# A graph layer's edge loop: second map three pairs ahead, half-array first maps, one-hot rows made early, and a product in two instructions

## What was changed

- `lens` holds two quads, one in partitions 0 and up and one in partitions 64 and up, and `wfc1` stands in both halves. `first_maps` makes the first maps of two quads together, once in two quads, as four products of 64 rows and 256 columns in turn between the halves. Lengths are loaded four quads ahead.
- The second map is made three pairs ahead of the tile sums (two before).
- The one-hot rows of a pair are made at the end of the pair before.
- VectorE's product of 512 columns is two of 256 columns, after the product with `gv`.
- The word of a quad is read ahead of it in all three engines (`fetch`), and ScalarE's window steps are counted in a register.

```diff
+HALF = P // 2
-        lens = sb("lens", [P, BQ, QT * P])
+        lens = sb("lens", [P, QT * P])
...
-                sp.dma_start(lens[0:NBAS, s, :], len_T[:, bass.ds(q * QT * P, QT * P)]).then_inc(len_loaded[s], 16)
+                sp.dma_start(lens[HALF * s:HALF * s + NBAS, :], len_T[:, bass.ds(q * QT * P, QT * P)]
+                             ).then_inc(len_loaded[s], 16)
...
-                        load_len((s + 3) % BQ, g * LQ + (s + 3))
+                        load_len(s % BQ, g * LQ + (s + 4))
...
-            act.dma_start(wfc1[0:NBAS, 0:H], w["W_fc1"]).then_inc(fc_loaded, 16)
+            for k in range(2):
+                act.dma_start(wfc1[HALF * k:HALF * k + NBAS, 0:H], w["W_fc1"]).then_inc(fc_loaded, 16)
...
                 with eng.Fori(0, BODIES) as g:
                     for s in range(BQ):
-                        eng.reg_load(word, row[0:1, bass.ds(g * BQ + (table * QUADS + s), 1)])
-                        quad(s, g, eng.snap(word), enter, window)
+
+                        def fetch():
+                            eng.reg_load(words[(s + 1) % BQ],
+                                         row[0:1, bass.ds(g * BQ + (table * QUADS + s + 1), 1)])
+
+                        quad(s, g, eng.snap(words[s]), enter, window, fetch)
...
# ScalarE
                 scale(s, 0)
+                fetch()
                 scale(s, 1)
                 silu(s)
+                if s == 0:
+                    act.reg_add(late, late, count)
+                    count = act.snap(late)
                 with act.If(count > 0):
                     with act.Fori(0, count):
                         advance(enter)
                     act.nop()
-
-            quads(act, 1, quad, advance)
+                if s == 0:
+                    act.reg_mov(late, 0)
+
+            quads(act, 1, quad, lambda enter: act.reg_mov(late, 1))
...
# VectorE
+            def make_hot(n, cols):
+                return nc.vector.tensor_tensor(hot[:, n], iota_f[:].unsqueeze(1).to_broadcast([P, 2, P]),
+                                               rel[:, cols].unsqueeze(2).to_broadcast([P, 2, P]), ALU.is_equal)
+
             def pair(s, h, g, round_):
                 n = s * 2 + h
-                take(dve, prod_free)
-                nc.vector.tensor_tensor(hot[:, n], iota_f[:].unsqueeze(1).to_broadcast([P, 2, P]),
-                                        rel[:, bass.ds(g * BT + n * 2, 2)].unsqueeze(2).to_broadcast([P, 2, P]),
-                                        ALU.is_equal).then_inc(wts_free, 1)
                 for j in range(2):
                     dve.wait_ge(gathered[n * 2 + j], round_)
                 take(dve, wts_ready)
                 gv = G[:, n, :, S:D].rearrange("p j (c u) -> p j c u", c=3)
                 nc.vector.tensor_tensor(dot[:, h], gv, wts[:, n, :, 1:4, S:MID], ALU.mult).then_inc(dot_done, 1)
-                op = nc.vector.tensor_tensor(prod[:, n, :, :, 0:S], wts[:, n, :, :, 0:S],
-                                             G[:, n, :, 0:S].unsqueeze(2).to_broadcast([P, 2, 4, S]), ALU.mult)
+                op = nc.vector.tensor_tensor(prod[:, n, :, 1:4, S:MID], gv,
+                                             wts[:, n, :, 0:1, S:MID].to_broadcast([P, 2, 3, V]), ALU.mult)
                 if h:
                     op.then_inc(idx_free, 1)
-                nc.vector.tensor_tensor(prod[:, n, :, 1:4, S:MID], gv,
-                                        wts[:, n, :, 0:1, S:MID].to_broadcast([P, 2, 3, V]), ALU.mult
-                                        ).then_inc(g_free, 1)
+                for j in range(2):
+                    op = nc.vector.tensor_tensor(prod[:, n, j, :, 0:S], wts[:, n, j, :, 0:S],
+                                                 G[:, n, j, 0:S].unsqueeze(1).to_broadcast([P, 4, S]), ALU.mult)
+                op.then_inc(g_free, 1)
                 take(dve, dot_done)
                 nc.vector.tensor_reduce(prod[:, n, :, 0, S:MID], dot[:, h].rearrange("p j c u -> p j u c"),
                                         AX.X, ALU.add).then_inc(prod_ready, 1)
+                take(dve, prod_free)
+                make_hot((n + 1) % BP, bass.ds(g * BT + (n * 2 + 2), 2)).then_inc(wts_free, 1)
...
# TensorE
+            def map_part(s, a, z):
+                h = HALF * s
+                return nc.tensor.matmul(bank_a[s][:, a:z], wfc1[h:h + HALF, :], lens[h:h + HALF, a:z],
+                                        start=True, stop=True, skip_group_check=True)
...
-                nc.tensor.matmul(bank_a[s][:], wfc1[:], lens[:, s, :], start=True, stop=True).then_inc(pre_ready, 1)
+                map_part(s, 0, QT * P).then_inc(pre_ready, 1)
+
+            def first_maps():
+                take(pe, len_loaded[1], 16)
+                take(pe, len_loaded[0], 16)
+                for a in range(0, QT * P, 2 * P):
+                    for s in (1, 0):
+                        op = map_part(s, a, a + 2 * P)
+                        if a:
+                            op.then_inc(pre_ready, 1)
...
-            def steady(s, enter, window):
-                q = parity(window)
-                take(pe, b_free)
-                second_map(1 - s, 0)
-                take(pe, prod_ready)
-                for j in range(2):
-                    tile_sum(2 * s, j, q)
-                take(pe, hid_ready)
-                second_map(1 - s, 1)
-                first_map(1 - s)
-                take(pe, prod_ready)
-                for j in range(2):
-                    tile_sum(2 * s + 1, j, q)
...
+            def ahead(s, h):
+
+                if h == 0:
+                    take(pe, hid_ready)
+                    second_map(1 - s, 1)
+                    if s == 0:
+                        first_maps()
+                else:
+                    take(pe, b_free)
+                    second_map(s, 0)
+
+            def quad(s, g, word, enter, window, fetch):
+                ahead(s, 0)
+                fetch()
...
                 with pe.Else():
-                    steady(s, enter, window)
+                    q = parity(window)
+                    for h in range(2):
+                        if h:
+                            ahead(s, 1)
+                        take(pe, prod_ready)
+                        for j in range(2):
+                            tile_sum(2 * s + h, j, q)
                     pe.nop()
```

More of the change, by code:

```diff
@@ L105, in gnn_kernel @@
         outs = sb("outs", [P, 2, D])
-        rel = sb("rel", [P, TILES])
+        rel = sb("rel", [P, TILES + 2])
         nb = sb("nb", [P, NB + 1])
@@ L187, in gnn_kernel @@
         len_free = sem("len_free")
+        len_mapped = sem("len_mapped")
         attr_free = sem("attr_free")
@@ L228, in quads @@
             reps = passes(eng)
-            word = eng.alloc_register("quad_word")
+            words = [eng.alloc_register(f"quad_word{s}") for s in range(BQ)]
             win = eng.alloc_register("window")
@@ L240, in quads @@
             with eng.Fori(0, reps) as rep:
+                eng.reg_load(words[0], row[0:1, table * QUADS:table * QUADS + 1])
                 with eng.If(rep > 0):
@@ L302, in _ @@
             reps = passes(sp)
-            take(sp, len_free)
+            sp.wait_ge(len_mapped, 1)
             load_len(0, 2)
+            sp.wait_ge(len_mapped, 2)
+            load_len(1, 3)
             take(sp, attr_free)
@@ L320, in _ @@
                 take(sp, attr_loaded[s], 16)
+            take(sp, len_loaded[1], 16)
         @block.gpsimd
@@ L432, in _ @@
             silu(0)
-            act.sem_inc(len_free, 1)
+            act.sem_inc(len_mapped, 1)
             silu(1)
-            act.sem_inc(len_free, 1)
+            act.sem_inc(len_mapped, 1)
             act.sem_inc(wts_free, BP - 1)
@@ L493, in advance, with quad @@
                     act.nop()
-            def quad(s, g, count, enter, window):
+            late = act.alloc_register("late_windows")
+            act.reg_mov(late, 0)
+            def quad(s, g, count, enter, window, fetch):
                 take(act, attr_loaded[s], 16)
                 scale(s, 0)
+                fetch()
                 scale(s, 1)
                 silu(s)
+                if s == 0:
+                    act.reg_add(late, late, count)
+                    count = act.snap(late)
                 with act.If(count > 0):
@@ L503, in quad @@
                     act.nop()
-            quads(act, 1, quad, advance)
+                if s == 0:
+                    act.reg_mov(late, 0)
+            quads(act, 1, quad, lambda enter: act.reg_mov(late, 1))
             act.drain().then_inc(attr_free, 1)
+            act.drain().then_inc(b_free, 1)
             for k in range(NB, NB + 5):
@@ L633, in _ @@
             dve.wait_ge(dst_loaded, 16)
-            nc.vector.tensor_copy(rel[:], dst_i[:])
+            nc.vector.memset(rel[:, TILES:], 0.0)
+            nc.vector.tensor_copy(rel[:, 0:TILES], dst_i[:])
             dve.drain()
```

(37 more changed lines are left out.)

## What the kernel has to compute

```python
h = relu(layernorm(x))
x1s, x1v = linear_l1(h)                 # 64 scalars, 32 x 3 vectors for each node
weight = silu(edge_len @ W_fc1) @ W_fc2 # per edge: 10 -> 100 -> 192
w0, w1, w2, w3 = split(weight, [64, 64, 32, 32])
gs, gv = x1s[edge_src], x1v[edge_src]   # gather
e_s, e_v = edge_attr[:, :1], edge_attr[:, 1:]
mid0a = w0 * gs * e_s
mid0b = w3 * (gv . e_v) / sqrt(3)
mid1a = w1[:, :, None] * gs[:, :, None] * e_v[:, None, :]
mid1b = w2[:, :, None] * gv * e_s[:, :, None]
agg = segment_sum(concat(mid0a, mid0b, mid1a, mid1b), edge_dst) / 4
out = x + C_S * linear_sc(h) + C_X * linear_l3(linear_l2(agg))
```

## Baseline

| | |
|---|---|
| time, median of 3 | 2391.47 us (2390.55 to 2391.83) |
| profiled execution | 2390.76 us, span 2388.9 us |
| granted TensorE clock | 0.994 of full speed |
| PE busy | 2235.3 us (94%) |
| ACT busy | 1884.1 us (79%) |
| DVE busy | 1718.6 us (72%) |
| POOL busy | 1615.8 us (68%) |
| gathers | 1568, 1605.5 us busy, 682.6 us idle before them, 379.4 us of it issue |

### Its profile

The page is one execution under the profiler, slowest core; times in us unless marked ns, Lnnn a source line. Parts: engine busy times, 40 slices in busy tenths (PEclk is TensorE's granted clock), DMA queues, the critical chain, the costliest instruction groups (busy, mean ns, idle before and its releaser), DMA issues. The chain is left out here.

```text
span 2388.9 us, 64593 instructions
## 1 busy us (share of the span) xinstructions
PE 2235.3 (94%) x9333; PEld 1500.4 (63%) x9334; DVE 1718.6 (72%) x4719; ACT 1884.1 (79%) x7078; POOL 1615.8 (68%) x1595
## 2 busy tenths in 40 slices
PE   7989999999999999999999999999999999999987
PEld 7956656666666666666666666666666566666655
DVE  8757777777777777777777777767777666766765
ACT  5878888888888888878778777878777777777765
POOL 1067777777777777777777667767666666666663
PEclk9989999999999999999999999999999999999999
DMA  5423323233332333333223223323222232222222
GB/s 178 147 62 70 69 67 71 69 71 72 70 72 69 73 73 72 71 73 70 70 68 71 69 67 74 70 68 74 70 70 67 68 71 68 68 67 69 70 64 52
DMA packets 252877, 176.29 MB, mean 74 GB/s; under 512 B 147935, under 2 KB 223432, under 8 KB 252854
## 3 DMA queue, kind: packets, MB, share of 16 engines
q0 software_dynamic: 75792, 129.45, 22.2%
q1 hardware_dynamic: 147772, 30.25, 6.5%
q10 hardware_dynamic: 29290, 16.31, 2.3%
HBM read 159.78 MB, written 16.05 MB: 74 GB/s over the span
## 5 line engine op out<-in xcount | busy, mean ns | idle before, releaser
L378 POOL DMA_INDIRECT G<-x_table,idx x1568 | 1605.5, 1024 | 682.6 <-issue 379.4
L447 ACT ACTIVATE work<-bank_b,attr 128x96 f32<-128x96 f32 x6272 | 1526.5, 360 | 451.4 <-ACTq L216 422.8
L839 PE MATMUL bank_c<-work 128*128 128x384 f32 x3136 | 1170.5, 493 | 47.6 <-PEq L216 35.7
L839 PEld LDWEIGHTS bank_c<-work 128*128 128x128 f32 x3136 | 567.1, 190 | 487.8 <-issue 322.1
L771 PEld LDWEIGHTS bank_b<-wfc,hid 128*128 128x128 f32 x3144 | 546.1, 191 | 277.6 <-issue 111.8
L771 PE MATMUL bank_b<-wfc,hid 128*128 128x192 f32 x3144 | 647.8, 329 | 57.9 <-PEq L216 57.0
L688 DVE TENSOR_TENSOR work<-work,G 128x512 f32<-128x512 f32 x784 | 536.8, 685 | 0.0
L687 DVE TENSOR_TENSOR dot<-G,work 128x192 f32<-128x192 f32 x784 | 280.3, 358 | 307.6 <-DVEq L216 284.7
L680 DVE TENSOR_TENSOR work<-iota_f,rel 128x256 f32<-128x256 f32 x784 | 330.6, 422 | 200.6 <-DVEq L216 185.5
L767 PE MATMUL bank_a<-lens,wfc 128*128 128x512 f32 x790 | 406.2, 596 | 4.7 <-PEq L216 4.7
L696 DVE TENSOR_REDUCE work<-dot 128x64 f32<-128x192 f32 x784 | 286.2, 365 | 0.0
(11 more groups left out here) (88 smaller groups left out, 681.4 us busy)
## 6 DMA issues: line engine op xcount, KB each, us to landing
G<-x_table,idx POOLq DMA_INDIRECT x1568
lens<-in_len_T SPq DMA_DIRECT2D x395, 20.0 KB
xin<-in_x SPq DMA_DIRECT2D x14, 560.0 KB, 5.2
x_table<-nodes SPq DMA_DIRECT2D x14, 560.0 KB, 3.3
xw<-in_x ACTq DMA_DIRECT2D x98, 80.0 KB
out<-outs ACTq DMA_DIRECT2D x97, 80.0 KB
idx<-in_src_q SPq DMA_DIRECT2D x396, 2.0 KB
attr<-in_attr_q SPq DMA_DIRECT2D x394, 8.0 KB
```

What stands on the lines that cost most here:

```text
L378: pool.indirect_dma_start(out=G[:, n, j, :], out_offset=None, in_=x1, in_offset=bass.IndirectOffsetOnAxis(ap=idx[:, s, h * 2 + j:h * 2 + j ...
L447: op = nc.scalar.activation(wts[:, r, j, c, :], bank_b[h][:, col:col + MID], ACT.Copy, scale=attr[:, s, 2 * h + j, c:c + 1])
L839: op = nc.tensor.matmul(bank_c[:, bass.ds(q, 1), 0:FEAT].rearrange("p o f -> p (o f)"), hot[:, n, j, :], prod[:, n, j].rearrange("p c f -> ...
```

## Forecast, written ahead of the run

TensorE was taken to set the pace away from windows, with GpSimd almost as tight and limiting the gain. Stretch by stretch 10, 23, 30, 38 and 9 us made 110 us, giving 2281 us, between 2215 and 2345 us.

## Measured

New time over old: 0.9442, so faster.

The changed kernel takes 2257.73 us (2256.38 to 2258.97) against 2391.28 us beside it: 133.6 us or 5.6% less, ratio 0.9442, 95% interval 0.9425 to 0.9458.

What follows compares the result with a forecast made beforehand.

Steps and rivals of the forecast that it cites:

- TensorE as the bound: Away from windows TensorE was said to set the pace, its work repeating every 4.74 us a quad.
- The term for the window stall: At 97 windows, earlier second map and one-hot rows save half a microsecond to one each, 50 to 95 us.
- early one-hot rows: VectorE at windows: made early, they help shorten the stall, sharing 50 to 95 us with the earlier second map.
- The half-array maps: TensorE's first maps: halves run side by side, one 0.86 us serves two quads, quad falls 0.43 to 4.31 us.
- shorter quad: Clean stretches: a quad falls by 0.25 to 0.3 us, over 392 quads 100 to 118 us.
- GpSimd's limit: GpSimd's 1568 gathers with issue take 1990 us; in the first half it gives about 25 us in 600 us.
- ScalarE as the next limit: ScalarE comes next after TensorE: scalings, SiLU and waiting fill 4.7 us a quad, with a floor of 4.4 us.
- Splitting VectorE's 512-column product: VectorE: adds perhaps 0.1 us a pair, bringing it to 4.4 us a quad; freed gather time left in the range.
- The rival for a slower kernel: TensorE: halves do not overlap, waits for ScalarE add 0.1 us a quad, ending at 2430 us; slower 0.07.

## Review

### Why the prediction was right in its direction and size, and where steps missed

**The main cause is the second map made three pairs ahead of the tile sums.** With it put back to two pairs in the changed kernel, all else kept, the kernel took 2361.0 us: 103 us of the 134 us were lost. With the deeper second map but long first maps, late one-hot rows and the whole product it took 2277.4 us against 2390.3 us, 113 us less. That kernel also had the first maps of two quads in one place, the words read early and VectorE's products in the new order, and what these brought is not isolated. Part of the 113 us may be theirs: with the lead put back to two pairs TensorE waited 9.5 us ahead of its second maps, against 47.3 us in the kernel before, though it then waited longer ahead of the tile sums. So the 103 us are shown for the depth, and how the 113 us divide is open. The gain is about as large with long first maps as with short ones.

**TensorE as the bound: right for the clean stretch, too little for the whole.** The forecast read 4.74 us a quad without a gap. But 392 such quads and 97 windows of 1.92 us are 2044 us, and the loop took 2247 us. The 203 us between them were the larger reserve: the 113 us of the deeper second map with long first maps came out of them. A quad in the timeline before shows how thin the slack was:

```profile
1203.28 0.36 DVE L687 TENSOR_TENSOR dot<-G,work 128x192 f32<-128x192 f32 x1 [0.40 <-ACT work L447]
...
1204.42 0.37 DVE L696 TENSOR_REDUCE work<-dot 128x64 f32<-128x192 f32 x1
...
1205.51 1.45 PE L839 MATMUL bank_c<-work 128*128 128x384 f32 x4
```

The second map at 1200.12 feeds the scalings from 1201.15, the products from 1203.28, a reduce that ends at 1204.79, and the tile sums at 1205.51. In the changed kernel a wait for the reduce is seen:

```profile
600.77 0.36 DVE L723 TENSOR_REDUCE work<-dot 128x64 f32<-128x192 f32 x1
...
601.56 1.55 PE L890 MATMUL bank_c<-work 128*128 128x384 f32 x4 [0.54 <-PEq L219]
```

There the sums start 0.43 us after its end, so in a stretch with no disturbance some 0.3 us are left of 5.4 us. A window uses this up. Taking each step's time beyond its length in a clean stretch, the kernel before lost 111 us around the first pair of tile sums behind the 97 windows, nothing at the second to eighth pair, and 20 us further away. One such place, where the second map should follow the sums by 1.29 us:

```profile
1909.48 1.53 PE L839 MATMUL bank_c<-work 128*128 128x384 f32 x4
...
1911.85 0.89 PE L771 MATMUL bank_b<-wfc,hid 128*128 128x192 f32 x4 [0.85 <-PEq L216]
```

With the deeper second map and long first maps the 111 us were 20 us.

**The term for the window stall: in the right place, under-sized.** The forecast gave the earlier second map and the early one-hot rows together 50 to 95 us, half a microsecond to one at each of 97 windows. The kernel before lost 1.1 us at each, and the deeper second map measured 103 us by itself. With the short first maps it helps at clean pairs too: at a lead of two pairs 113 us were lost away from the first pair behind a window, in the changed kernel 59 us.

**The early one-hot rows: the sign was wrong.** They were counted as a help at windows. With the rows back at the head of their pair, all else kept, the kernel took 2244.0 us and not 2257.7 us. The early rows stand ahead of the window's own steps in VectorE's order: the first of these starts 1.07 us after the reduce ahead of it, on average over the windows, and 0.65 us with the rows late. From 400 to 1000 us, with few windows, both kernels make 464 gathers; from 1000 to 1600 us it is 450 against 454. That this delay makes the 14 us is argued, not isolated.

**The half-array maps: side by side, as assumed, but with a cost at both ends, and mostly hidden.** The step said that one 0.86 us stands for two quads and TensorE's quad falls from 4.74 to 4.31 us. It fell to 4.51 us. Side by side, the products went as fast as forecast: pairs of records 0.216 us apart, four of them, are the 0.86 us. The change to products of 64 rows and back was put at nothing and takes 0.39 us for each two quads: 0.09 us in the step ahead, 0.10 us at the first record, 0.09 us at the last and 0.10 us in the tile sums behind. With both quads' maps in the same half of the rows they took 1.92 us, and the kernel 2347.4 us, so the overlap of the halves is real. The Trainium skill, TensorEngine Tiling (Array Packing), Key Properties, says that tiles execute loads and products in parallel and that a change of tiling mode drains the engine; the trace agrees with the first (1.07 against 1.92 us) and fits the second with these 0.39 us. With first maps over all rows the changed kernel took 2295.6 us: the maps brought 38 us out of the 90 us of work that they saved. The forecast had 100 to 118 us for a shorter quad ahead of GpSimd's limit.

**ScalarE as the next limit: its floor was put too high.** With its 16 scalings, SiLU and wait it was given 4.4 us a quad. In the changed kernel it did one in 4.24 us without a wait, from 604.89 to the next scalings at 609.13, less than TensorE's 4.51 us:

```profile
604.89 3.82 ACT L461 ACTIVATE work<-bank_b,attr 128x96 f32<-128x96 f32 x16 [1.20 <-ACTq L219]
608.49 0.71 ACT L444 ACTIVATE hid<-bank_a 128x512 f32<-128x512 f32 x1
609.13 3.21 ACT L461 ACTIVATE work<-bank_b,attr 128x96 f32<-128x96 f32 x13
```

From 4.74 us to a floor of 4.4 us would have been 0.34 us, where the sum took 0.25 to 0.3 us; TensorE's quad gave 0.23 us.

**GpSimd's limit: right where it was placed, and movable.** The forecast allowed 23 us between 400 and 1000 us. The same 452 gathers took 16 us less, with GpSimd's waits as before (27.7 and 25.0 us), so the gain there came from shorter gathers (991 ns against 1022 ns). With VectorE's product whole again it was 7 us, so 9 of the 16 us are the split's. By the same count the next two stretches of 600 us gave 46 and 57 us, where the forecast had 30 and 38 us. Splitting VectorE's 512-column product had been counted as a cost of 0.1 us a pair in the sum, with its effect on the gathers left to the range; it took 0.07 us a pair of VectorE's busy time and brought 10 us: with the product whole again the kernel took 2267.8 us and the mean gather 1021 ns against 1002 ns. Not every gather that meets the product is long, as the forecast had it. In the kernel before, the 264 gathers that began while the product ran took 1205 ns on average, the 476 that began while VectorE was idle 946 ns, and one that had begun 0.34 us ahead of the product (at 1203.21) took 0.94 us. The Trainium skill, GPSIMD Engine Reference, Specifications, says that GpSimd's interfaces to SBUF, the on-chip memory, are shared with VectorE, with contention when VectorE reads two SBUF inputs; the trace agrees in that the 203 gathers that began under VectorE's reduce, which reads one input, took 945 ns.

**The rival for a slower kernel** had the halves not overlap and TensorE wait for ScalarE at each pair. With halves that do not overlap at all the kernel still took 2347.4 us, below the 2390 us of before.

**The total** came close because errors met: 110 us forecast and 134 us measured, with the shorter quad over-sized (38 us), the depth under-sized (103 us) and the early rows with the wrong sign (14 us lost). That they met so near is luck.

### What to carry to other kernels

When a chain runs from one engine over two others and back, compare its length with the lead that the order of instructions gives it, not only with the busy share of the engine: here one pair more of lead was worth 103 us in a kernel whose page showed TensorE 94 to 95% busy. Work out the bound engine's own work (clean period times count, plus the special steps) and subtract it from the loop's time; what is left is the most that a deeper lead can win. Ask also what it costs to enter and leave a special form of an instruction, and do it as seldom as the buffers allow. Put work that is only early, not needed, behind the steps that others wait for.

### What the runs showed of the hardware

- Two float32 products of 64 rows in different halves of TensorE's rows run side by side: four of 256 columns took 1.07 us in two halves and 1.92 us in one.
- A record of 256 columns took 0.216 us over 64 rows as over 128. The change to products of 64 rows and back cost 0.39 us, half of it at the ends of the products and half in the steps around them (4.06 against 3.67 us from second map to second map, in one half of the rows and over all rows).
- The order among them made no difference (1.07 us for one half after the other, 1.07 us in turn). The records start in pairs in both: read one by one from the trace, 6 ns apart in turn (605.633 and 605.639 us) and 14 ns apart in the other order (605.160 and 605.174 us), though the first two instructions then use the same half. The semaphore steps of the second and the fourth product stand at the last pair of records (605.912 and 605.925 us) in all 196 groups, where records in the program's order would have them at the fourth and the eighth. So an instruction of the second half starts ahead of an earlier one of the first.
- VectorE's products reach GpSimd: the mean gather took 1021 ns beside products of 512 columns and 1002 ns beside two of 256, all else kept. In the kernel before, gathers that began under the product of 512 columns took 1205 ns, those that began under the one-input reduce or with VectorE idle 945 and 946 ns.
